# Attention computed kind by kind, and a mixture of experts with streamed first weights, on one core

**Profiler page.** One profiled execution on the slowest core, in us unless ns is written; L12 is line 12 of the kernel. 1 busy time (PEld: TensorE's weight loads), 2 busy tenths in 40 slices (PEclk: granted clock), 3 DMA queues, 4 the chain that ended last, 5 costly groups with the idle time before them and its releaser, 6 DMA issues.

```text
span 875.6 us, 23015 instructions
## 1 busy us (share of the span) xinstructions
PE 737.6 (84%) x4455; PEld 498.9 (57%) x4456; DVE 583.0 (67%) x2980; ACT 580.8 (66%) x1426; POOL 562.9 (64%) x596
## 2 busy tenths in 40 slices
PE   5788679999998999999999999999998795099940
PEld 4566446666665666666666666666665573066620
DVE  5676867777776777777777777777776442045636
ACT  3554567777777777777777777777776564056730
POOL 2015536777767777777777777777777777746640
PEclk9998889999999999999999999999999999589975
DMA  8512123333333333333333333332222222189958
GB/s 303 171 53 65 53 76 93 99 98 99 97 94 97 97 97 97 97 97 98 98 97 97 97 97 97 97 98 86 75 74 81 77 77 70 52 257 314 313 182 342
DMA packets 78257, 104.08 MB, mean 119 GB/s; under 512 B 16000, under 2 KB 52864, under 8 KB 77936
## 3 DMA queue, kind: packets, MB, share of 16 engines
q1 hardware_dynamic: 56208, 59.06, 24.0%
q0 software_dynamic: 17376, 35.90, 11.4%
q10 hardware_dynamic: 4608, 8.39, 2.5%
HBM read 57.97 MB, written 45.32 MB: 118 GB/s over the span
## 4 chain that ended last, share of the span: by engine, by line
PE 32%; issue 20%; POOL 16%; DMA 11%; ACT 8%; DVE 3%; SPq 2%; ACTq 1%; POOLq 1%; DVEq 0%
PE bH L586 11%; POOL dispatched L449 9%; DMA dispatched<-hx,slot 7%; PE bO L597 6%; POOL expert_rows L464 6%; PE bE L492 5%; ACT hx L630 3%; PE bXH L578 3%; PE bT L503 2%; POOL dispatched L456 2%; PE bXH L574 2%; PE bT L511 2%; DMA al_h2T<-expert_rows 1%; ACT sc L625 1%; PE bR L519 1%
## 5 line engine op out<-in xcount | busy, mean ns | idle before, releaser
L464 POOL DMA_INDIRECT expert_rows<-yo,xg x271 | 268.7, 992 | 125.4 <-issue 76.0
L449 POOL DMA_INDIRECT dispatched<-hx,slot x256 | 256.2, 1001 | 104.4 <-issue 82.2
L586 PE MATMUL bH<-w,xh 128*128 x542 | 282.3, 603 | 0.5 <-DVE hid L1019 0.3
L597 PEld LDWEIGHTS bO<-w3s,xh 128*128 128x128 f32 x1084 | 161.0, 192 | 142.1 <-issue 139.2
L1019 DVE TENSOR_TENSOR hid<-sl,bH 128x256 f32<-128x256 f32 x271 | 113.6, 419 | 132.1 <-ACT sl L701 121.5
L697 ACT ACTIVATE xh<-bXH 128x384 f32<-128x384 f32 (+1 forms) x274 | 134.3, 490 | 71.2 <-PE bXH L578 58.5
L597 PE MATMUL bO<-w3s,xh 128*128 x1084 | 168.5, 278 | 3.6 <-issue 1.8
L860 DVE COPY_PREDICATED sel_lk<-mask,bE 128x256 f32<-128x256 uint16 x256 | 113.1, 442 | 59.4 <-PE bE L492 40.0
L492 PE MATMUL bE<-sc,hT 128*128 128x512 f32 x256 | 127.6, 622 | 17.3 <-ACT hT L645 14.1
L701 ACT ACTIVATE sl<-bH 128x256 f32<-128x256 f32 x271 | 105.7, 390 | 43.4 <-PE bH L586 40.3
L574 PE MATMUL bXH<-ident,xg 128*128 128x128 f32 x271 | 79.2, 292 | 44.2 <-DMA xg<-dispatched 31.9
(11 more groups left out here) (110 smaller groups left out, 921.3 us busy)
## 6 DMA issues: line engine op xcount, KB each, us to landing
xg<-dispatched SPq DMA_DIRECT2D x271, 65.0 KB, 1.9
xall<-in_x SPq DMA_DIRECT2D x32, 256.0 KB
adji<-in_adj_t SPq DMA_DIRECT2D x32, 256.0 KB
sc<-expert_rows SPq DMA_DIRECT2D x16, 512.0 KB
out_x<-xall ACTq DMA_DIRECT2D x32, 256.0 KB
expert_rows<-yo,xg POOLq DMA_INDIRECT x271, 2.2
w<-in_w SPq DMA_DIRECT2D x1, 4096.0 KB, 14.9
dispatched<-hx,slot POOLq DMA_INDIRECT x256
```

The costliest lines, as they stand in the source:

```text
L449: nc.gpsimd.indirect_dma_start(out=xs[:, :], out_offset=bass.IndirectOffsetOnAxis(ap=slot[b][:, n:n + 1], axis=0), in_=hx[b][:, n * ROW:(n ...
L464: nc.gpsimd.indirect_dma_start(out=y[:, :], out_offset=bass.IndirectOffsetOnAxis(ap=xg[o % RING][:, D:D + 1].bitcast(U32), axis=0), in_=yo ...
L586: nc.tensor.matmul(bH[h_ % 2][:, :], xh[h_ % 2][:, 0:P], w12[:, bass.ds(e * (2 * HID), 2 * HID)], start=True, stop=True).then_inc(s_hp, 1)
L597: last = nc.tensor.matmul(bO[:, 0:D], xh[(c - 1) % 2][:, (1 + h) * P:(2 + h) * P], w3s[:, bass.ds(e * (2 * D) + h * D, D)], start=(h == 0) ...
```

**Starting point.**

| what | before |
| --- | --- |
| time, median of 3 runs | 877.02 us |
| the profiled execution's own time | 877.35 us |
| its span in the trace | 875.6 us |
| TensorE matmul / weight load busy | 737.6 us (84%) / 498.9 us (57%) |
| VectorE busy | 583.0 us (67%) |
| ScalarE busy | 580.8 us (66%) |
| GpSimd busy | 562.9 us (64%) |
| DMA moved | 104.08 MB, mean 119 GB/s |

**Computes.**

```python
h = layernorm(x)
for k in range(4):                                  # one score matrix for each kind of edge
    e[k] = leaky(einsum('bid,bjd->bij', h * a[k], h))
alpha = sigmoid(where(adj == k + 1, e[k], -max))    # adj is drawn from 0 and 1 here
x = x + einsum('bij,bjd->bid', alpha, h) + bias
h2 = layernorm(x)
probs = softmax(h2 @ gate_w + gate_b)
p, i = top_k(probs, 2);  p = p / sum(p)
for each row and each of its two experts e:
    x = x + p[e] * ((silu(h2 @ w1[e]) * (h2 @ w2[e])) @ w3[e])   # 128 -> 256 -> 128
```

**Patch.** The lag of the experts goes from seven groups to six, the loop over the middle groups is written out in full, and the order of the steps is a new one. The scores of the attention are computed for one kind and four graphs at a time instead of four kinds and one graph; the first kind is written with a penalty `pen` added where the edge is of another kind, so that GpSimd's memset of `sel` is gone, and the other three kinds are copied under masks as before. In the first expert product the weights are now the fixed operand and the rows the moving one, so that the product comes out transposed and needs no transposes of `hid` after it. These weights, 256 KB a tile, are loaded from DRAM for each tile into a ring of four; from tile 232 on VectorE copies them from the full set in on-chip memory.

```diff
-LAG = 7
+LAG = 6
...
-DEPTH = 4
+DEPTH = 3
+HRING = 4
+WRING = 4
...
+        wt = [sb(f"wt{r}", [P, 2 * HID]) for r in range(WRING)]
...
+        sc = sb("sc", [P, KINDS, GB * P])
+        mask = sb("mask", [P, KINDS - 1, GB * P], U16)
+        pen = sb("pen", [P, GB * P])
...
-        ORDER = [("F", 0), ("T1", 0), ("EVA", 0), ("RA", 3), ("NB", 1), ("MIX", 5), ("LIST", 4), ("D3", 4),
-                 ("F", 1), ("EVB", 0), ("MIX", 5),
-                 ("F", 2), ("EVC", 0), ("MIX", ALL), ("GT", 3),
-                 ("F", 3), ("MASK", 0), ("E01", 0), ("H2A", 2), ("H2B", 2), ("LROW", 4), ("PREF", 3),
-                 ("F", 4), ("SLOT", 3), ("LISTB", 4), ("CP01", 0), ("MIX", ALL), ("PADS", 4), ("HX", 2), ("T2", 2),
-                 ("H2T", 2), ("D0", 3),
-                 ("F", 5), ("OUT", 1), ("E23", 0), ("ADJ", -1), ("NX", -2), ("MIX", ALL), ("D1", 3), ("H1A", -1),
-                 ("F", 6), ("X1", 1), ("CP23", 0), ("MIX", 3), ("H1B", -1), ("LOG", 2), ("D2", 3),
-                 ("F", 7), ("MIX", ALL), ("LG", 2), ("NY", 1), ("TANH", 0), ("LOAD", 0)]
...
+        ORDER = [("F", 0), ("T1", 0), ("LISTB", 3), ("X1", 1), ("MIX", ALL), ("NY", 1), ("LOG", 2), ("EVA", 0), ("D2", 3),
+                 ("F", 1), ("LOAD", 0), ("E0", 0), ("EVB", 0), ("NB", 1), ("MIX", 8), ("D3", 3), ("PADS", 3),
+                 ("F", 2), ("E1", 0), ("EVC", 0), ("LG", 2), ("RA", 2), ("CP0", 0), ("MIX", ALL), ("HX", 2),
+                 ("F", 3), ("E2", 0), ("CP1", 0), ("MIX", ALL), ("H2A", 1),
+                 ("F", 4), ("E3", 0), ("PREF", 2), ("CP2", 0), ("MIX", ALL), ("GT", 2), ("H2B", 1), ("ADJ", -1),
+                 ("F", 5), ("CP3", 0), ("SLOT", 2), ("MIX", ALL), ("H1A", -1),
+                 ("F", 6), ("T2", 1), ("LIST", 2), ("MIX", ALL), ("MASK", -1), ("TANH", 0), ("D0", 2),
+                 ("F", 7), ("OUT", 0), ("LROW", 2), ("NX", -2), ("MIX", ALL), ("H2T", 1), ("H1B", -1), ("D1", 2)]
+
+        FIRST_ORDER = [step for step in ORDER if step[0] != "F"]
+        for at in range(len(FIRST_ORDER) - 1, -1, -1):
+            if FIRST_ORDER[at][0] in ("T1", "E0", "E1", "E2", "E3", "T2", "LROW"):
+                FIRST_ORDER.insert(at, ("WARM", 10))
+        LAST_S = (TILES + DEPTH + TPG * LAG) // (2 * TPG)
...
-        LOOP = (5, GROUPS // 2 - 2)
-
         def program(eng, fn):
-            for s in range(LOOP[0]):
-                walk(fn, s, s, s)
-            with eng.Fori(LOOP[0], LOOP[1]) as s:
-                walk(fn, s, LOOP[0], LOOP[1] - 1)
-            for s in range(LOOP[1], LAST_S + 1):
+            for s in range(LAST_S + 1):
                 walk(fn, s, s, s)
...
+        def copied(s, c):
+
+            return isinstance(s, int) and tile(s, c) >= FIRST_SUM
...
+                            wait(sp, s_d0[b], (s - 1) * (GB * 16))
+                            apart(sp)
+                            wait(sp, s_d1[b], (s - 1) * (GB * 16))
+                        if isinstance(s, int) and u == GROUPS + 3:
                             sp.wait_ge(s_pads, 16 * E)
 
                     row = sp.value_load(tiles[0:1, 1, bass.ds(tile(s, c), 1)], min_val=0, max_val=XS_ROWS // P - 1)
+                    if not copied(s, c):
+                        e = sp.value_load(tiles[0:1, 0, bass.ds(tile(s, c), 1)], min_val=0, max_val=E - 1)
+                        wait(sp, s_hp, tile(s, c - WRING) + 1)
+                        sp.dma_start(wt[c % WRING][:, :], w12d[bass.ds(e * P, P), :]).then_inc(s_wt[c % WRING], 16)
                     wait(sp, s_y[c % YRING], 16 * lap(s, c - RING, YRING))
                     sp.dma_start(xg[c % RING][:, :], xs[bass.ds(row * P, P), :]).then_inc(s_xg[c % RING], 16)
...
-                if step == "T1":
-
-                    wait(pool, s_lk, u)
-                    apart(pool)
-                    nc.gpsimd.memset(sel[:, :], NEG).then_inc(s_clr, 1)
...
-                if step in ("E01", "E23"):
-
-                    wait(pe, s_sc, u + 1)
-                    pair = 0 if step == "E01" else 1
-                    wait(pe, s_sel, (u * 2 + pair) * KINDS)
-                    for g in (2 * pair, 2 * pair + 1):
-                        nc.tensor.matmul(bE[:, g % 2, :], hT[:, g * P:(g + 1) * P], sc[:, g, :, :].rearrange("p k i -> p (k i)"),
-                                         start=True, stop=True).then_inc(s_e, 1)
+                if step in ("E0", "E1", "E2", "E3"):
+
+                    k = int(step[1])
+                    wait(pe, s_sc, u * KINDS + k + 1)
+                    if k == 0:
+                        wait(pe, s_x1, u)
+                    elif k == 1:
+                        wait(pe, s_h2T, u - 1)
+                    wait(pe, s_sel, u * KINDS + k - 1)
+                    for g in range(GB):
+                        last = nc.tensor.matmul(bE[:, k % 2, g * P:(g + 1) * P], hT[:, g * P:(g + 1) * P], sc[:, k, g * P:(g + 1) * P],
+                                                start=True, stop=True)
+                    last.then_inc(s_e, 1)
...
+                        last = nc.tensor.matmul(bE[:, 0, g * D:(g + 1) * D], al[:, g * P:(g + 1) * P], hN[b][:, g * D:(g + 1) * D],
                                                 start=False, stop=True, skip_group_check=True)
                     last.then_inc(s_go, 1)
                 if step == "T2":
 
                     wait(pe, s_h2, u + 1)
-                    wait(pe, s_sc, (u + 3) if not (isinstance(s, int) and u + 2 >= GROUPS) else GROUPS)
+                    wait(pe, s_sel, KINDS * (u + 2) if not (isinstance(s, int) and u + 2 > GROUPS) else KINDS * GROUPS)
...
-                if has(s, x_) or has(s, t_):
+                if has(s, x_):
-                    wait(pe, s_xh, tile(s, c))
-                    last = None
-                    if has(s, x_):
-                        wait(pe, s_xg[x_ % RING], 16 * lap(s, x_, RING))
-                        last = nc.tensor.transpose(bXH[:, 0:P], xg[x_ % RING][:, 0:D], ident[:, :])
-                    if has(s, t_):
-                        wait(pe, s_hid, tile(s, t_) + 1)
-                        for h in range(2):
-                            last = nc.tensor.transpose(bXH[:, (1 + h) * P:(2 + h) * P], hid[t_ % 2][:, h * P:(h + 1) * P], ident[:, :])
-                    last.then_inc(s_tp, 1)
+                    wait(pe, s_xT, tile(s, x_))
+                    wait(pe, s_xg[x_ % RING], 16 * lap(s, x_, RING))
+                    nc.tensor.transpose(bX[:, 0:P], xg[x_ % RING][:, 0:D], ident[:, :]).then_inc(s_tp, 1)
                 if has(s, h_):
-                    e = expert(s, h_)
-
-
-                    wait(pe, s_xh, tile(s, h_) + 1)
+
+                    if copied(s, h_):
+                        pe.wait_ge(s_wc, tile(s, h_) - FIRST_SUM + 1)
+                    else:
+                        wait(pe, s_wt[h_ % WRING], 16 * lap(s, h_, WRING))
+                    wait(pe, s_xT, tile(s, h_) + 1)
                     wait(pe, s_hid, tile(s, h_) - 1)
-                    nc.tensor.matmul(bH[h_ % 2][:, :], xh[h_ % 2][:, 0:P], w12[:, bass.ds(e * (2 * HID), 2 * HID)],
-                                     start=True, stop=True).then_inc(s_hp, 1)
+                    for j in range(4):
+                        last = nc.tensor.matmul(bH[h_ % 2][:, j * P:(j + 1) * P], wt[h_ % WRING][:, j * P:(j + 1) * P],
+                                                xT[h_ % 2][:, :], start=True, stop=True)
+                    last.then_inc(s_hp, 1)
...
-                        last = nc.tensor.matmul(bO[:, 0:D], xh[(c - 1) % 2][:, (1 + h) * P:(2 + h) * P],
+                        last = nc.tensor.matmul(bO[:, 0:D], hid[o_ % HRING][:, h * P:(h + 1) * P],
...
-                nc.scalar.activation(sc[:, :, k, :], bT[:, :].rearrange("p (g i) -> p g i", g=GB), ACT.Copy,
-                                     scale=acol[:, k:k + 1])
+                nc.scalar.activation(sc[:, k, :], bT[:, :], ACT.Copy, scale=acol[:, k:k + 1]).then_inc(s_sc, 1)
...
-                        act.wait_ge(s_ln, (u + 3) * NORM + NORM)
-                        wait(act, s_disp[b], s * (2 * GB * 16))
+                        act.wait_ge(s_ln, (u + 2) * NORM + NORM)
+                        wait(act, s_d0[b], s * (GB * 16))
...
-                        nc.scalar.activation(xh[c % 2][:, lo:hi], bXH[:, lo:hi], ACT.Copy).then_inc(s_xh, 1)
+                    x_, h_, o_ = c, c - 1, c - DEPTH
+                    if has(s, x_):
+                        wait(act, s_tp, tile(s, x_) + 1)
+
+                        wait(act, s_hp, tile(s, x_) - 1)
+                        nc.scalar.activation(xT[x_ % 2][:, :], bX[:, 0:P], ACT.Copy).then_inc(s_xT, 1)
...
-            def select(s, b, pair):
+            def select(s, b, k):
 
                 u = s * 2 + b
-                at = (u * 2 + pair) * KINDS
-                wait(dve, s_mask, u + 1)
-                wait(dve, s_clr, u + 1)
-                wait(dve, s_e, u * GB + 2 * pair + 2)
-                into = sel[:, pair * 2 * P:(pair + 1) * 2 * P].rearrange("p (g i) -> p g i", g=2)
```

(148 more changed lines are left out.)

15 lines of the change are left out of this document (4 added, 11 removed).

**Forecast.** GpSimd's issue of indirect DMAs was taken as the bound, 20.3 us a group. From 877 us it took 31 (groups), 15 (opening) and 5 (pads), giving 826 us; it said 828 us, range 805 to 862.

**After the run.** The kernel now needs 4.5% less time.

The changed kernel took 836.84 us (median of 4 runs, 829.01 to 840.62) against 875.37 us for the kernel before (873.13 to 877.85): a ratio of 0.9548, 95% interval 0.9471 to 0.9624. The forecast was 828 us with a range of 805 to 862. The profiled execution took 840.62 us, its span is 838.9 us.

What follows compares the result with a forecast made beforehand.

Steps and rivals of the forecast that it cites:

- The main cause: Through most of the run GpSimd, issuing an indirect DMA every 1.27 us, sets the time; removing its memset helps.
- GpSimd stood behind ScalarE: Second normalisation: ScalarE stood 69.6 us behind dispatches, 2.2 us a group, TensorE and GpSimd behind it; later writing ends this.
- TensorE left without a price: Expert products: hid's two transposes go, first product takes eight short passes instead of two; unpriced because GpSimd ends last.
- 31 us in the groups: Middle groups: 20.7 us a group, 1.2 us less than before, over some 26 groups.
- 15 us for the lag: Opening: one group less of lag starts experts earlier; 15 us counted of 18.7 us a group.
- priced the weight stream by its bytes: Weight loads: 256 KB a tile, 0.93 us of all queues, some 7.4 us a group, expected hidden; DMA share about 0.7.
- The floor: Middle groups: GpSimd's 16 indirect DMAs, eight dispatches and eight stores of expert rows, take at least 20.3 us a group.
- 5 us for pads stored earlier: Near the end: TensorE waits 31.9 us for tiles behind pad stores; earlier pads give about 5 us back.
- VectorE's copies of the weights: Tail of the run: these copies were expected to be hidden; no time was given for them.
- The way to a slower kernel: Middle groups: stream delays weights and dispatched rows, 23 us or more a group, about 887 us; chance of slower 0.09.

**Why the prediction was right, and which term was mis-sized.**

**The main cause was named rightly: GpSimd's program.** The forecast took GpSimd, which issues the indirect DMAs, for the engine that sets the time of a group. Before, GpSimd issued 16 of them a group, mostly 1.27 us apart, and lost a memset and a wait behind ScalarE besides. The change took both away. Of the 36.7 us by which the span of the changed kernel is shorter, 15.5 us lie before the first tile, 13.9 us in the groups and 7.3 us behind tile 200; without the shorter lag 29.6 us of 43.4 us lie in the groups, and these are GpSimd's. With everything of the change but its shorter lag, a group took 20.70 us instead of 21.89 us, and the kernel 834.71 us instead of 876.84 us. The memset alone, put back into that kernel on a tile that nobody reads, made a group 21.16 us and the kernel 843.65 us. The rest, some 0.7 us a group, is as much as the wait: 22 waits of 1.0 us where 0.30 us is the usual gap, about one a group, gone in the changed kernel. The two make up the 1.19 us of a group; but the wait was not put back by itself, so its share is argued and not shown.

**Why the wait went is not what the forecast said.** The forecast held that GpSimd stood behind ScalarE, and ScalarE behind the dispatches that free its buffer. With the whole change but the shorter lag, ScalarE stands behind them as long as before. Its waits between 150 and 620 us, before and then with that lag of seven (us in total, times, longest):
```profile
ACT hx L630 <- DMA dispatched<-hx,slot: 49.8, 22, 4.4
```
```profile
ACT hx L632 <- DMA dispatched<-hx,slot: 50.3, 20, 4.6
```
Yet in that kernel no wait of GpSimd was longer than 0.3 us, while other engines had time to spare. So the wait of GpSimd went without a shorter stand of ScalarE; which part of the new order took it away stays open.

The Trainium skill, Perfetto Trace Analysis, section What "DMA-bound" means, names the issuing engine's sequencer as a bound of its own beside the DMA engines. The trace agrees: with the lag of seven GpSimd was without a pause at a DMA share of 0.72.

**TensorE left without a price: right for the groups.** The forecast put no price on the work that the change takes off TensorE. Two transposes of 128 columns a tile, as many as the change had taken away, 1.7 us a group, put back with the lag at seven, made TensorE busy for 465 of 470 us in the middle, and the group stayed at 20.58 us. The kernel took 839.63 us against 834.71 us without them, a difference that the intervals don't separate; in the profiles some 4 us more lie behind tile 200.

**The step that failed: 31 us in the groups, added to 15 us for the lag.** The forecast expected 20.7 us a group for the kernel as changed, 1.2 us less than before, over 26 groups. Measured were 21.33 us and 13.9 us saved over 25 groups. The 15 us for the opening came, 15.5 us (though the forecast took the opening for 131 us long, and the first tile starts at 118.7 us), but the two terms could not be added. With a lag of six SyncE must wait at the turn of a group, ahead of its first tile, for dispatches that have hardly landed: 26.2 us in 470 us, nothing with a lag of seven. The late tiles made GpSimd wait up to 1.9 us for the rows it stores, 17.0 us in all. With the old lag the groups saved 29.6 us, close to the 31 us forecast, and the opening 0.8 us. So no gain of the shorter lag shows in the total: 836.84 us with six, 834.71 us with seven, ratios of 0.9548 and 0.953 with intervals that overlap.

**Why the wait at the turn could not be made good.** The forecast priced the weight stream by its bytes, 7.4 us a group, and its share of the DMA engines came out at 0.71 as reckoned. It did not price what the stream costs SyncE: reading the expert and issuing one more DMA made a tile 2.18 us of its program, 17.4 us a group. A further register load of 0.55 us a tile, with no byte more, made a group 24.1 us and the kernel 923.07 us. Taking the one load and its address arithmetic away brought a group to 20.9 us (831.55 us), and so did a quarter of the bytes at the same number of DMAs (831.95 us). In both, TensorE still waited for tiles, 27.0 and 33.8 us where it had been 37.8 us, but GpSimd no longer did. So GpSimd's waits needed both: a SyncE with 1.6 us of slack a group, and landings made longer by the traffic. In the chain of the changed kernel that ended last they stand as links:
```profile
564.51 3.65 DMA dispatched<-hx,slot
575.40 4.15 DMA xg<-dispatched
```
Such a link of a dispatch, counted from its start on GpSimd, was 2.3 us long before. The Trainium skill, Perfetto Trace Analysis, section DMA Instruction — SWDGE (GPSIMD), says that the profiled end of such an instruction is the writing of the last descriptor and not the end of the transfer. The trace agrees: a dispatch shows 0.97 us of work on GpSimd, and the link of its data in the chain is 3.65 us. How much of the 0.4 us each of the two has by itself stays open. The 0.4 us comes from one execution of each kernel; in the totals the gain of about 5 us lies within the spread of the runs.

**The floor was set a little low.** The forecast counted 1.27 us for every DMA of GpSimd, 0.97 us of it work, 20.3 us a group. Where GpSimd never paused and had no memset, a group took 20.6 to 20.9 us, since some DMAs took longer: in the mean the stores of expert rows 1,012 to 1,038 ns (969 ns before) and the dispatches 973 to 990 ns (1,006 ns before).

**The end.** The forecast gave 5 us for pads stored earlier, and 7.3 us were saved behind tile 200. The long wait of TensorE for the tiles behind the pads fell from 30.7 us to 19.1 us. Here are its waits there before, between 634 and 790 us (us in total, times, longest), and then the long one after:
```profile
PE bXH L574 <- DMA xg<-dispatched: 31.9, 2, 30.7
```
```profile
735.03 0.45 PE L578 MATMUL bX<-ident,xg 128*128 128x128 f32 x1 [19.13 <-DMA xg<-dispatched]
```
All ten of its waits for tiles between 690 and 800 us are 29.7 us, though, hardly less than before. VectorE's copies of the weights, which the forecast held to be hidden there, stand behind none of TensorE's waits in that stretch.

**The way to a slower kernel** that the forecast named was a weight stream that delays tiles until a group takes 23 us. It happened in kind and not in size: 0.6 us a group at a lag of six, and 0.4 us of it cured by fewer bytes or by fewer instructions.

**What to carry to other kernels.**

Gains at two ends of a ring of engines need not add: here a shorter lag took its gain out of the slack that had hidden a wait elsewhere, so ask which wait it brings next to an engine without slack. Price a stream twice, by its bytes and by the program of the engine that issues it; here the second had the less room, 1.6 us of slack a group, while the DMA engines were busy for 0.71 of the time. Before a price is put on an engine's relief, find the engine that never pauses: here 0.4 us of memset on GpSimd counted in full, and 1.7 us of transposes on TensorE not at all in the groups.

**What the runs showed that was not expected.**

One register load on SyncE, with the arithmetic behind it, took 0.55 us a tile (2.18 to 2.73 us between tiles), as much as issuing one of the DMAs (0.53 us between the two of a tile), and 0.55 us more made the kernel 10% longer. TensorE at 465 of 470 us busy, 99%, with two transposes a tile put back, was not what set the pace. Stores of expert rows took GpSimd 4 to 7% longer in the mean than before wherever GpSimd did not pause in the changed kernel, also with a quarter of the streamed bytes; why was not found out.
